# A language-model tower on one core: the sum over eight experts moves from the vector engine to GpSimd

### Which function is being tuned?

```python
H = gelu(xf @ W1 + b1)
probs = softmax(H @ Wg + bg)
assign = argmax(probs)
for e in range(8):
    y = H @ Wd[e] + bd[e]
    sel = (assign == e)[:, None]
    out = out + where(sel, probs[:, e:e+1] * y, 0.0)
```

### Which lines change?

In units 2 to 6 (five of eight) DVE only multiplies. POOL adds the halves of the eight products in three steps (8 to 4, 4 to 2, 2 to 1); each step waits for the one before. DVE signals each product with one semaphore and waits on the count of POOL's steps before it writes over a place of the buffer, and again before it adds the sum to the stream.

```diff
+        POOL_UNITS = range(2, LAST)
...
+            for n in range(len(POOL_UNITS) * T):
+                s, t = POOL_UNITS[n // T] % 2, n % T
+                d = dtmp[s][:, t % 2, :, :]
+                pool.wait_ge(product_ready, n + 1)
+                pool.tensor_tensor(d[:, :, 0:4], d[:, :, 0:4], d[:, :, 4:8], ALU.add).then_inc(sum_step, 1)
+                pool.wait_ge(sum_step, 3 * n + 1)
+                pool.tensor_tensor(d[:, :, 0:2], d[:, :, 0:2], d[:, :, 2:4], ALU.add).then_inc(sum_step, 1)
+                pool.wait_ge(sum_step, 3 * n + 2)
+                pool.tensor_tensor(acc[:, t, :], d[:, :, 0:1].rearrange("p d a -> p (d a)"),
+                                   d[:, :, 1:2].rearrange("p d a -> p (d a)"), ALU.add).then_inc(sum_step, 1)
...
+                if q.n in POOL_UNITS:
+                    sums = 3 * T * (q.n - POOL_UNITS[0])
+                    for t in tiles[::2]:
+                        if sums + 3 * t > 0:
+                            dve.wait_ge(sum_step, sums + 3 * (t - 1))
+                        lagging(product(t))
+                        if sums + 3 * t > 0:
+                            dve.wait_ge(sum_step, sums + 3 * t)
+                        lagging(product(t + 1))
+                        dve.sem_inc(d_done, 1)
+                        dve.sem_inc(product_ready, 1)
+                        all_done()
+                        dve.sem_inc(d_done, 1)
+                        dve.sem_inc(product_ready, 1)
+                    return
...
             def add_experts(q):
                 s = parity(q)
+                if q.n in POOL_UNITS:
+                    dve.wait_ge(sum_step, 3 * T * (q.n - POOL_UNITS[0] + 1))
```

More of the change, by code:

```diff
@@ L236, in lm_tower @@
         logits_read = sem("logits_read")
+        product_ready, sum_step = sem("product_ready"), sem("sum_step")
         mout_ready, rlog_ready = sem("mout_ready"), sem("rlog_ready")
```

### Where does the old version spend its time?

How to read it: one execution, slowest core, us unless ns; L and a number is a source line. 1 busy time by engine, 2 the same in 40 slices (tenths; PEclk the granted TensorE clock), 3 DMA queues, 4 the chain that set the end, 5 groups by cost and what they waited for, 6 DMA issues and landing times.

```text
span 1034.2 us, 14018 instructions
## 1 busy us (share of the span) xinstructions
PE 681.8 (66%) x3859; PEld 444.9 (43%) x3862; DVE 620.1 (60%) x1745; ACT 306.8 (30%) x730; POOL 313.4 (30%) x292
## 2 busy tenths in 40 slices
PE   0446367977978868789694668335699979993000
PEld 0213124535445345364450244131698878983000
DVE  4345997787977887779887977867421111215121
ACT  0322052263343632634331433111233323330000
POOL 1036550000000000000000177710577357724774
PEclk9977776996988969879795678655555656555555
DMA  2962210000001000000000020010243334432111
GB/s 54 379 120 61 53 29 1 21 1 21 1 0 22 1 1 21 1 1 1 1 1 0 3 105 26 26 26 3 62 111 107 89 84 111 112 90 77 37 36 38
DMA packets 80752, 49.98 MB, mean 48 GB/s; under 512 B 54592, under 2 KB 73408, under 8 KB 79552
## 3 DMA queue, kind: packets, MB, share of 16 engines
q1 hardware_dynamic: 72512, 40.99, 15.1%
q0 software_dynamic: 8192, 8.40, 3.0%
HBM read 17.87 MB, written 23.10 MB: 40 GB/s over the span
## 4 chain that ended last, share of the span: by engine, by line
PE 52%; DVE 23%; issue 8%; ACT 8%; POOL 6%; SPq 1%; DMA 1%; DVEq 0%; POOLq 0%; ACTq 0%
PE wide L707 11%; PE outp L930 11%; PE wide L806 8%; POOL idx_all L522 6%; DVE ht L1132 4%; PE outp L738 3%; PE outp L833 3%; PE outp L790 3%; PE outp L837 3%; PE wide L728 2%; ACT xt L546 2%; PE wide L730 2%; PE trp L696 1%; DVE xn L1033 1%; SPq L371 1%
## 5 line engine op out<-in xcount | busy, mean ns | idle before, releaser
L510 POOL DMA_INDIRECT xs_dram<-xn_all,x_rows x128 | 129.0, 1008 | 534.5 <-DVEq L1262 496.1
L1305 DVE TENSOR_TENSOR ering<-outp,idx_all 128x64 f32<-128x64 f32 x256 | 39.5, 216 | 166.1 <-PE outp L930 166.1
L930 PE MATMUL outp<-moe_w,ht 128*128 x512 | 116.3, 406 | 16.2 <-DVEq L1295 8.1
L930 PEld LDWEIGHTS outp<-moe_w,ht 128*128 128x128 f32 x512 | 108.4, 313 | 23.3 <-issue 23.3
L806 PE MATMUL wide<-ffn_wd,ht 128*128 128x512 f32 x256 | 117.1, 606 | 1.7 <-DVEq L1113 1.7
L657 ACT ACTIVATE ht<-wide,moe_b 128x128 f32<-128x128 f32 x256 | 72.9, 367 | 152.3 <-PE wide L707 142.7
L707 PE MATMUL wide<-ering,moe_w 128*128 128x128 f16 x768 | 96.4, 297 | 11.0 <-DVEq L1255 5.1
L696 PE MATMUL trp<-ident,xs 128*128 128x128 f16 x384 | 36.2, 256 | 99.0 <-DVEq L1058 48.7
L546 ACT ACTIVATE xt<-trp 128x512 f16<-128x512 f16 (+1 forms) x56 | 34.4, 662 | 206.3 <-PE trp L696 206.3
L707 PEld LDWEIGHTS wide<-ering,moe_w 128*128 x768 | 87.1, 145 | 17.7 <-issue 13.0
L522 POOL DMA_INDIRECT idx_all<-ys_dram,y_rows x64 | 63.4, 990 | 46.6 <-DMA ys_dram<-ering 27.4
(11 more groups left out here) (204 smaller groups left out, 1193.1 us busy)
## 6 DMA issues: line engine op xcount, KB each, us to landing
xs_dram<-xn_all SPq DMA_DIRECT2D x8, 1024.0 KB, 15.2
ys_dram<-ering SPq DMA_DIRECT2D x64, 128.0 KB
idx_all<-idx_dram SPq DMA_DIRECT2D x8, 512.0 KB, 5.4
h_all<-in_L_ffn_W SPq DMA_DIRECT2D x8, 512.0 KB, 7.2
xs_dram<-xn_all,x_rows POOLq DMA_INDIRECT x128
idx_all<-in_L_ffn_b SPq DMA_DIRECT2D x1, 2048.0 KB
out<-h_all SPq DMA_DIRECT2D x8, 256.0 KB, 2.6
ering<-xs_dram SPq DMA_TRANSPOSE x64
```

Of the source, the lines that this page charges most:

```text
L510: pool.indirect_dma_start(out=xs_dram[half][:, :], out_offset=bass.IndirectOffsetOnAxis(ap=x_rows[half][:, k, t:t + 1], axis=0), in_=xn_al ...
L930: last = pe.matmul(outp[o][:, j * D:(j + 1) * D], hbt[u][:, j * P:(j + 1) * P], moe_w2[:, bass.ds(e, 1), :].rearrange("p a n -> p (a n)"), ...
```

### What were the times without the change?

| | before |
|---|---|
| time, median of 3 runs | 1036.69 us (1036.14 to 1036.76) |
| profiled execution: time, span | 1035.95 us, 1034.2 us |
| PE busy | 681.8 us (66%) |
| DVE busy | 620.1 us (60%) |
| POOL busy | 313.4 us (30%) |
| ACT busy | 306.8 us (30%) |
| chain that ended last | PE 52%, DVE 23%, ACT 8%, issue 8%, POOL 6% |

### What was expected?

The prediction took a chain over all engines, without DVE where the change acts, to bound middle units. About 2.6 us exposed after the last changed unit, plus possible contention, gave 1036.7 + 3 = 1039.7 us, range 1036.3 to 1049.

### Faster or slower?

New time over old: 1.0056, so slower.

The kernel takes 1042.00 us (1040.77 to 1043.44, 5 runs) where the kernel before takes 1036.17 us beside it. The ratio is 1.0056, with an interval of 1.0040 to 1.0072: 4.1 to 7.5 us more. The profiled execution took 1043.44 us, the longest of the five, and its span is 1041.7 us. Between the two pages DVE's busy time falls from 620.1 to 600.1 us, and POOL's rises from 313.4 to 371.4 us.

The account below looks back on a forecast made before the run.

Parts of the forecast that it names:

- the step that hides the middle units: Units 2 to 5: DVE idles 4.27 us ahead of the convolution, so a unit absorbs about 2.5 to 3 us of delay.
- the last changed unit: Unit 6, before the router's one-hot rows: no slack while TensorE idles 15.00 us, so about 2.6 us of delay is exposed.
- a tree so dear that every unit is over its slack: GpSimd's sums in the changed units: at 2.1 us a tile the slack is exceeded everywhere, giving about 1050 us.
- The tree's price: GpSimd's sum of one tile: 0.9 us for the elements plus about 0.8 us for operations and semaphores, about 1.7 us.
- the half's length: Second half of a changed unit: the addition waits for all four sums, 0.8 + 4 x 1.7 = 7.6 us instead of 5.0.
- The first half: First half of a changed unit: products end after 1.4 us + 2 sums, about 4.9 us, against about 5.0 us before.
- The prediction's way to a faster kernel: Last changed unit: with a tree of 1.2 us a tile, DVE's work ends about 1 us sooner, 1035.5 us; faster 0.05.
- The contention: DVE and GpSimd working side by side: may add to the exposed 2.6 us, within the 3 us forecast.

### Why was the prediction right, and where a step of it was wrong?

The forecast was 1039.7 us with a range of 1036.3 to 1049 us, and slower as the likeliest side. The kernel took 1042.00 us, 5.8 us above the 1036.17 us beside it. The side and the range held. The forecast slowdown of 3 us was about half of the measured one, and the step that hides the middle units was wrong. The forecast put all of its 3 us on the last changed unit. That unit alone costs 3.5 us (2.3 to 4.8) and the four units ahead of it alone cost 5.5 us (4.1 to 6.8). The range held because it reached up to 1049 us, for a tree so dear that every unit is over its slack.

**Main cause.** DVE gives up 27.0 us of sums (40 of 0.675 us) and then waits 33.5 us for the trees on GpSimd. The costly place is the second half of a unit, which ends in a wait of 2.7 us ahead of the addition to the stream, because the last four sums must be there: it takes 7.56 us instead of 4.97 us. With only this half on GpSimd the kernel took 1042.26 us (+0.57%, interval 0.44 to 0.70%), the whole loss; in its trace the lag behind the kernel before grows most behind the last two changed units, by 1.5 us behind unit 5 and 3.2 us behind unit 6. With only the first half there it took 1038.00 us (+0.20%).

**The tree's price: nearly right, and the half's length partly by luck.** 1.7 us per tile was estimated. Trees back to back start 1.54 us apart, and their three additions are busy 0.73 + 0.40 + 0.31 = 1.44 us. The second half was put at 7.6 us and took 7.56 us, but two errors cancel: the four trees are about 0.6 us shorter than estimated, and the sum left out that the first tree starts 0.92 us after the first product instead of 0.8 us and that the third starts almost 0.4 us late. DVE signals the third product only behind its wait for the second tree. No run moves this signal. The first half was put at 4.9 us (1.4 + 2 x 1.7 is 4.8) and took 5.20 us, against 4.99 us before. The prediction's way to a faster kernel, a tree of 1.2 us, comes to 0.6 us by the same sums (1.2 us less in the first half, 0.6 us more in the second) and not to about 1 us.

**The last changed unit: right in kind, too small in size.** It was to show its delay in full because DVE goes from it straight to the routing. With the tree in that unit alone the kernel took 1039.94 us (+0.34%), and TensorE's idle time before the routing rose from 15.00 to 18.70 us. That is 3.7 us and not the 2.6 us that the sum took: 0.2 us of the first half and 0.9 us of a longer layer norm come on top.

**The contention: named, priced at 0.4 us at most.** The sum rounds 2.6 up to 3 us for it. In units 3 and 4 it makes the layer norm 0.9 us longer. While a tree of the first half runs, the two centring operations of the layer norm take 1.29 us instead of 0.76 us and the two squaring ones 1.06 us instead of 0.75 us, and the tree's first addition takes 0.99 us instead of 0.73 us. The sum over the channels just ahead of them took 0.69 us beside a tree, as without one. All the slowed DVE operations read two inputs from SBUF, the on-chip memory. The Trainium skill's GPSIMD Engine Reference says in "8. Key points" that GpSimd shares its SBUF interfaces with VectorE and contends with instructions of it that have two inputs there. This trace agrees, with the numbers above. This cost is not the main one: it is absent with the second half alone on GpSimd, and the loss stayed.

**The slack of units 2 to 5: the step that failed.** The prediction said that 2.5 to 3 us of slack hide the delay of these units. With the tree in units 2 to 5 alone, and the last unit untouched, the kernel took 1041.99 us (+0.53%, 0.40 to 0.66%). Three things were missed. First, the delay is 3.7 us and not 2.6 us: with the second half alone, whose delay is 2.6 us, units 2 to 4 passed on no more than 0.2 us each in the trace. Second, the slack was read at one place, the state-space rows. TensorE meets DVE at two earlier ones, the rows of the embedding (0.68 us of new wait behind unit 3) and the signal that frees a bank of its output memory (0.57 us). With 1.07 us at the place that was read these are 2.3 us of new waits. Third, the slack was read behind unit 3, where 8 of the 32 matmuls of the attention scores ran at the lower clock level (granted clock 0.51). Behind unit 5 they ran at the higher level (1.00), and TensorE reached the rows 0.7 us after they were ready, not 2.4 us. In the trace of the changed kernel the lag of the convolution behind the kernel before grows by 0.2, 0.7 and 0.4 us behind units 2, 3 and 4, by 2.9 us behind unit 5 and by 3.8 us behind unit 6. With the tree in unit 5 alone that unit passed on 2.5 us in the trace, and the kernel took 1037.79 us (+0.20%, 0.08 to 0.33%).

**Why units 3 and 4 passed on so little.** In the kernel before, the 8 slower matmuls came 0.43 us apart, which is 512 columns at the lower of the two clock levels (1.2 GHz), and after the change all came 0.22 us apart (2.4 GHz). That gives back 8 x 0.21 = 1.7 us of the 2.3 us. Behind unit 5 it went the other way: all 32 were fast before, and after the change 8 took 0.56 to 0.63 us instead of 0.38 us. The kernel with the tree in units 2 to 5 shows the same at these places. Whether the delay moves the lower level from one unit to another is not shown. With the tree in units 2 to 4 alone 12 expert matmuls of the untouched unit 6 took 7.09 us instead of 5.40 us, but with the tree in unit 5 alone the same 12 of unit 2, ahead of the change, took 7.09 us as well. There is one trace of each kernel, and no run holds the clock fixed.

**Open.** The parts don't add up. By their ratios, units 2 to 4, unit 5 and unit 6 each alone cost 3.5, 2.1 and 3.5 us, 9.1 us in sum, where all together cost 5.8 us (4.1 to 7.5); the two halves alone sum to 8.0 us. Each part is known to about 0.9 to 1.4 us either way, so the first gap is barely clear of noise and the second is not. In the trace of the changed kernel the addition of unit 6 is 9.1 us late and the span ends 7.5 us late. Of these 9.1 us, 1.0 us was there behind unit 1, ahead of the change. The stretch from the last convolution to the end, which no kernel changes, takes 366.9 to 368.9 us over the eight traces, so about 1 us of this difference is no more than traces differ by. Why units 2 to 4 cost 3.5 us (2.2 to 4.9) by the time of their own run is open: in that trace they pass on 1.4 us to the convolution behind unit 4.

### What carries over to other kernels?

Work that moves to a slower engine costs its latency wherever the old engine needs the result soon. Count the chain from the last operand to the first use (here four trees of 1.54 us through two buffer places), with the waits that a signal stands behind, not the busy time that is saved. Measure the slack at every meeting of the two engines and behind every unit, not at one of them, and remember that where an engine goes on without a partner, as ahead of the routing here, the slack is nil. Look at the granted clock where a slack is read: here the same place had 2.4 us of it behind a stretch at 0.51 and 0.7 us behind one at 1.00.

### What did the runs show of the hardware that was not expected?

- GpSimd's elementwise addition costs more per element when it is short: 2048 elements took 4.13 us (2.0 ns each), and 256, 128 and 64 elements took 0.73, 0.40 and 0.31 us (2.9, 3.1 and 4.8 ns each). The Trainium skill's GPSIMD Engine Reference says in "7. Performance pitfalls for Q7 kernels" that reads with a step over 8 bytes cost more per element. The last addition reads with a step of 32 bytes, and no run here separates this from a fixed part.
- Contention was seen on both sides, in DVE's operations with two inputs in SBUF (0.76 to 1.29 us) and in GpSimd's addition beside them (0.73 to 0.99 us). It was not seen in the products, of which one input is in PSUM: they took 0.69 us beside a tree, and 0.68 us on average in the kernel before.
- The place where TensorE runs at the lower clock level differs from trace to trace for the same work: 12 expert matmuls of unit 2 took 5.40 us in the kernel before and 7.09 us in the kernel whose first change is in unit 5, at a mean granted clock of 1.00 and 0.76.
